# Nine short forks in TensorE's program instead of one long one, and a reordering of five engines around it

**Profile.** One profiled execution on the slowest core, in us unless ns is written; L12 is line 12 of the kernel. 1 busy time (PEld: TensorE's weight loads), 2 busy tenths in 40 slices (PEclk: granted clock), 3 DMA queues, 4 the chain that ended last, 5 costly groups with the idle time before them and its releaser, 6 DMA issues.

```text
span 81.3 us, 1755 instructions; the slowest of 8 cores (77.7 to 81.3 us)
## 1 busy us (share of the span) xinstructions
PE 72.0 (89%) x457; PEld 46.8 (58%) x457; DVE 57.0 (70%) x152; ACT 46.8 (58%) x96; POOL 24.5 (30%) x37
## 2 busy tenths in 40 slices
PE   4999889999980999999999999299999999999940
PEld 1353524464620574354445888197899897898820
DVE  0067857999589807406999999999797988934120
ACT  3303849984300199999997752403433499495920
POOL 5015539143000001200488434603913543220000
PEclk9999999999999579999999999965999999999998
DMA  0878899610100059920000000000000000000111
GB/s 0 246 135 219 267 380 318 222 66 4 16 4 0 8 189 260 370 93 0 0 4 8 0 0 0 0 0 8 0 0 0 0 0 4 0 8 4 65 65 65
DMA packets 3326, 6.15 MB, mean 76 GB/s; under 512 B 368, under 2 KB 1008, under 8 KB 3312
## 3 DMA queue, kind: packets, MB, share of 16 engines
q1 hardware_dynamic: 3168, 5.85, 23.4%
q10 hardware_dynamic: 144, 0.13, 0.5%
HBM read 5.59 MB, written 0.39 MB: 74 GB/s over the span
## 4 chain that ended last, share of the span: by engine, by line
PE 81%; issue 6%; DVE 4%; ACT 3%; POOL 2%; DVEq 0%; ACTq 0%; POOLq 0%
PE bank L1103 11%; PE bank L1104 11%; PE bank L1107 10%; PE bank L1190 9%; PE bank L1345 7%; PE bank L1112 7%; PE bank L1194 4%; PE bank L1242 3%; PE bank L1284 2%; PE bank L1249 2%; PE bank L1317 2%; POOL s_lo L385 2%; PE bank L1318 2%; PE bank L1324 2%; DVE wh_raw L802 1%
## 5 line engine op out<-in xcount | busy, mean ns | idle before, releaser
L374 POOL TENSOR_TENSOR rstd<-var_eps,minus_half 128x2 f32<-128x2 f32 x10 | 8.0, 801 | 13.1 <-DVE var_eps L748 13.1
L1104 PE MATMUL bank<-xin_hi,wh_lo 128*128 128x512 f16 (+1 forms) x32 | 10.4, 326 | 0.0
L1107 PE MATMUL bank<-xin_lo,wh_hi 128*128 128x512 f16 (+1 forms) x32 | 10.4, 326 | 0.0
L1103 PE MATMUL bank<-xin_hi,wh_hi 128*128 128x512 f16 (+1 forms) x32 | 10.4, 326 | 0.0
L380 POOL TENSOR_TENSOR xin_lo<-hs,xin_hi 128x256 f16<-128x256 f32 x4 | 3.4, 872 | 20.1 <-ACT xin_hi L509 20.1
L1112 PE MATMUL bank<-const-bfloat16-1.0 128*128 128x512 bf16 x17 | 6.6, 536 | 1.1 <-PEq L116 1.1
L385 POOL TENSOR_TENSOR s_lo<-wh_raw,s_hi 128x512 f16<-128x512 f32 x4 | 5.5, 1371 | 4.6 <-ACT s_hi L535 4.6
L522 ACT ACTIVATE z<-bank,lead_sb 128x512 f32<-128x512 f32 (+1 forms) x8 | 4.6, 577 | 3.6 <-PE bank L1107 3.5
L1103 PE MATMUL bank<-xm_hi,w_hi 128*128 128x256 f16 (+1 forms) x12 | 4.3, 361 | 2.5 <-issue 2.4
L794 DVE TENSOR_TENSOR_SCAN hs<-a,bb 128x512 f32<-128x512 f32 x4 | 5.8, 1450 | 0.0
L782 DVE SCALAR_TENSOR_TENSOR bb<-bank,bh,z 128x512 f32<-128x512 f32 (+1 forms) x8 | 4.8, 600 | 1.0 <-PE bank L1107 0.8
(11 more groups left out here) (138 smaller groups left out, 193.5 us busy)
## 6 DMA issues: line engine op xcount, KB each, us to landing
wz_raw<-wz SPq DMA_DIRECT2D x4, 256.0 KB, 5.9
wh_raw<-wh SPq DMA_DIRECT2D x2, 512.0 KB, 9.6
up_raw<-up SPq DMA_DIRECT2D x3, 256.0 KB, 4.8
dn_raw<-dn SPq DMA_DIRECT2D x3, 256.0 KB, 5.0
w_raw<-w SPq DMA_DIRECT2D x2, 256.0 KB, 5.6
mid_sb<-mid SPq DMA_DIRECT2D x1, 384.0 KB, 7.0
lead_sb<-lead SPq DMA_DIRECT2D x1, 274.0 KB, 3.4
lead_sb<-own SPq DMA_DIRECT2D x1, 256.0 KB, 5.4
```

What stands on the lines that cost most here:

```text
L374: nc.gpsimd.tensor_tensor(rstd[n][:, at], var_eps[n][:, at], minus_half[:, 0:len(tiles)], ALU.pow).then_inc(s_rstd[n], 1)
L1103: nc.tensor.matmul(psum, w_hi[n][:, block, w_cols], v_hi, start=first, stop=False)
L1104: nc.tensor.matmul(psum, w_lo[n][:, block, w_cols], v_hi, start=False, stop=False)
L1107: return nc.tensor.matmul(psum, w_hi[n][:, block, w_cols], v_lo, start=False, stop=final)
```

**Starting point.**

| what | value |
|---|---|
| time, median of 3 (lowest, highest) | 82.18 us (82.16, 82.81) |
| the profiled execution's own time | 82.81 us |
| span in the profile, slowest core (core 4) | 81.3 us |
| spans of the even cores 0, 2, 4, 6 | 80.0, 79.9, 81.3, 80.8 us |
| spans of the odd cores 1, 3, 5, 7 | 78.1, 78.8, 78.5, 77.7 us |
| core 4, busy: TensorE (PE), VectorE (DVE), ScalarE (ACT), GpSimd (POOL) | 72.0, 57.0, 46.8, 24.5 us |
| shares of the chain that ended last: PE, issue, DVE, ACT, POOL | 81%, 6%, 4%, 3%, 2% |
| silu table load of ScalarE in core 4 | 1.28 us from 28.19 us |
| first load behind the fork, `wo`, core 4 | issued at 28.22 us |

**Task.**

```python
mod = (silu(c) @ wmod)                       # per batch: sa, ca, ga, sb, cb, gb
h = layernorm(x) * (1 + ca) + sa             # x: 4 x 1024 x 128
# gated recurrence, width 512
x_in, x_skip = silu(h @ W1 + b1), silu(h @ W2 + b2)
z, h_t = sigmoid(x_in @ Wz + bz), x_in @ Wh + bh
hs[t] = (1 - z[t]) * hs[t-1] + z[t] * h_t[t] # a scan along the 1024 tokens
x = x + ga * ((x_skip + hs) @ Wo + bo)
h = layernorm(x) * (1 + cb) + sb
# experts: 8 of them, each for a fixed block of 256 tokens
xa = layernorm(h, g, b) @ attn_w + attn_b + h
y = gelu(xa @ w1[e] + b1[e]) @ w2[e] + b2[e]
x = x + gb * gelu(y @ next_w + next_b)
```

**Modification.** TensorE's two arms are cut into nine pieces each, and the program holds nine `If`/`Else` pairs in a row: `late_1` or `early_1`, then `late_2` or `early_2`, and so on. Within the pieces some products change places. ScalarE's even arm begins with an activation of one column that calls for the silu table, and then with the split of `up1`; its odd arm begins with the split of `up2`. The load of `wo` moves ahead of the fork, and the loads of the expert weights wait for no semaphore any more. Five of the even core's eight `s_lo` subtractions and all four of the odd core go from GpSimd to VectorE, the same work on another engine. In the odd arm nine filler matmuls (`keep_busy`, 512 columns each, whose result nobody reads) stand in the last chain. The orders of VectorE and ScalarE change to fit.

```diff
@@ -324,16 +324,14 @@
                 sp.dma_start(out_d[:, r.cols(p)], result[:, r.cols(p)]).then_inc(s_stored, 16)
 
             def early():
-                sp.wait_ge(s_skip_psum, 1)
-                for n in ("wo", "up0", "dn0", "up1", "dn1", "up2", "dn2"):
+                for n in ("up0", "up1", "up2", "dn0", "dn1", "dn2"):
                     load_weight(n)
                 store(EARLY, 0)
                 store(EARLY, 1)
                 sp.wait_ge(s_stored, 32)
 
             def late():
-                sp.wait_ge(s_xin_psum, J + 1)
-                for n in ("wo", "up2", "dn2"):
+                for n in ("up2", "dn2"):
                     load_weight(n)
                 store(LATE, 0)
                 sp.wait_ge(s_stored, 16)
@@ -352,6 +350,7 @@
             for k in range(2):
                 load_piece("wh", k)
             sp.dma_start(bo_rows, rows_d.broadcast_to([P, D])).then_inc(s_rows_in, 16)
+            load_weight("wo")
             odd = sp.partition_id() % 2
             with sp.If(odd == 1):
                 late()
@@ -398,14 +397,9 @@
                 mixed_low(r, 0, 0)
                 mixed_low(r, 0, 1)
                 mixed_low(r, 0, 2)
-                mixed_low(r, 0, 3)
-                mixed_low(r, 1, 0)
                 rsqrt(2, 0, r.parts[0])
                 rsqrt(2, 1, r.parts[1])
-                mixed_low(r, 1, 1)
                 rsqrt(3, 0, r.parts[0])
-                mixed_low(r, 1, 2)
-                mixed_low(r, 1, 3)
                 rsqrt(3, 1, r.parts[1])
                 rsqrt(2, 2, r.parts[2])
                 rsqrt(3, 2, r.parts[2])
@@ -416,10 +410,6 @@
                 own_low(1, N)
                 own_low(2, N)
                 own_low(3, N)
-                mixed_low(r, 0, 2)
-                mixed_low(r, 0, 3)
-                mixed_low(r, 0, 0)
-                mixed_low(r, 0, 1)
                 rsqrt(2, 0, r.parts[0])
                 rsqrt(2, 1, r.parts[1])
                 rsqrt(3, 0, r.parts[0])
@@ -576,13 +566,14 @@
 
             def early():
                 r = EARLY
+                load_table(ACT.Silu)
+                split_hi("up1")
+                block_skip_plane(0)
                 own_plane(0, SLOT)
-                block_skip_plane(0)
                 own_plane(1, SLOT)
                 block_skip_plane(1)
                 own_plane(2, SLOT)
                 block_skip_plane(2)
-                own_high(0, SLOT)
                 block_skip_plane(3)
                 own_plane(3, SLOT)
                 front_skip_plane(0)
@@ -591,40 +582,40 @@
                 front_skip_plane(3)
                 gate_plane(r, 0, 0)
                 output_weight_high()
+                load_table(ACT.Sigmoid)
+                own_high(0, SLOT)
+                gate_plane(r, 0, 1)
                 own_high(1, SLOT)
-                gate_plane(r, 0, 1)
+                gate_plane(r, 0, 2)
                 split_hi("up0")
                 own_high(2, SLOT)
-                load_table(ACT.Sigmoid)
                 own_high(3, SLOT)
-                gate_plane(r, 0, 2)
-                mixed_high(r, 0, 0)
...
@@ -642,46 +633,47 @@
 
             def late():
                 r = LATE
+                split_hi("up2")
                 own_plane(0, N)
                 own_plane(1, N)
+                own_plane(2, N)
                 last_skip_plane(0)
                 own_high(0, N)
+                last_skip_plane(1)
                 own_high(1, N)
-                own_plane(2, N)
                 own_plane(3, N)
-                last_skip_plane(1)
+                last_skip_plane(2)
                 own_high(2, N)
-                last_skip_plane(2)
+                own_high(3, N)
+                load_table(ACT.Silu)
                 last_skip_plane(3)
-                load_table(ACT.Sigmoid)
-                split_hi("up2")
-                own_high(3, N)
-                output_weight_high()
                 gate_plane(r, 0, 0)
                 gate_plane(r, 0, 1)
+                output_weight_high()
                 gate_plane(r, 0, 2)
                 gate_plane(r, 0, 3)
                 gate_plane(r, 1, 0)
+                load_table(ACT.Sigmoid)
...
@@ -802,6 +794,12 @@
                 nc.vector.scalar_tensor_tensor(out=sum_plane(r, u, j), in0=hs[:, j, tokens], scalar=UNSCALE,
                                                in1=skip[:, j, at], op0=ALU.mult, op1=ALU.add).then_inc(s_sum, 1)
 
+            def mixed_low(r, u, j):
+                dve.wait_ge(s_s_hi[j], u + 1)
+                at = sum_cols(r, u)
+                nc.vector.tensor_tensor(s_lo[:, j, at], sum_plane(r, u, j), s_hi[:, j, at], ALU.subtract
+                                        ).then_inc(s_s_lo[u][j], 1)
+
             def centred_attention():
                 dve.wait_ge(s_wa_mean, 1)
...
@@ -915,6 +913,7 @@
                 r = EARLY
                 gated_weight()
                 residual_rows(r)
+                split_lo("up1")
                 centred_attention()
                 driven(r, 0, 0)
                 split_lo("wo", wo_gated)
@@ -930,11 +930,11 @@
                 scanned(r, 0, 3)
                 driven(r, 1, 0)
                 summed(r, 0, 3)
-                split_lo("up1")
                 scanned(r, 1, 0)
-                split_lo("up0")
+                summed(r, 1, 0)
+                mixed_low(r, 0, 3)
                 driven(r, 1, 1)
-                summed(r, 1, 0)
+                mixed_low(r, 1, 0)
                 scanned(r, 1, 1)
                 residual1(r, 0)
@@ -950,35 +950,38 @@
                 modulated2(r, 0)
                 driven(r, 1, 2)
                 stats3(r, 0)
+                modulated2(r, 1)
+                moments3(r, 0)
                 scanned(r, 1, 2)
-                moments3(r, 0)
-                modulated2(r, 1)
                 variance3(r, 0)
+                next_bias_column(r)
+                stats3(r, 1)
                 driven(r, 1, 3)
-                next_bias_column(r)
+                summed(r, 1, 2)
+                attended(r, 0)
                 scanned(r, 1, 3)
-                summed(r, 1, 2)
+                moments3(r, 1)
                 summed(r, 1, 3)
-                attended(r, 0)
-                stats3(r, 1)
-                moments3(r, 1)
                 variance3(r, 1)
+                mixed_low(r, 1, 1)
+                mixed_low(r, 1, 2)
+                mixed_low(r, 1, 3)
                 attended_low(r, 0)
+                attended(r, 1)
                 residual1(r, 2)
-                attended(r, 1)
                 stats2(r, 2)
                 moments2(r, 2)
                 variance2(r, 2)
...
@@ -1391,39 +1398,51 @@
                 nc.tensor.matmul(bank[1][:, P:P + 1], raw["wa"][:, 0], cols[:, C_LB:C_LB + 1], start=True, stop=True
                                  ).then_inc(s_lb_psum, 1)
 
-            def early():
-                r = EARLY
+            def early_1():
                 own_plane(0, SLOT)
                 block_skip_plane(0)
                 own_plane(1, SLOT)
                 block_skip_plane(1)
                 block_skip_plane(2)
                 own_plane(2, SLOT)
+                own_plane(3, SLOT)
                 block_skip_plane(3)
-                own_plane(3, SLOT)
                 front_skip_plane(0)
                 front_skip_plane(1)
                 front_skip_plane(2)
                 front_skip_plane(3)
+
+            def early_2():
                 hidden_front(0, 2 * J)
                 mean_of_attention(2 * J)
                 hidden_front(1, 2 * J)
+
+            def early_3():
                 hidden_front(2, 2 * J)
+
+            def early_4():
+                r = EARLY
                 hidden_front(3, 2 * J)
                 gate_plane(r, 1, 0)
+
+            def early_5():
+                r = EARLY
                 hidden_plane(r, 1, 0)
+                output_high(r, 1, 0, 0)
                 gate_plane(r, 1, 1)
                 hidden_plane(r, 1, 1)
                 output_high(r, 0, 0, 0)
                 output_low(r, 0, 0, 0)
                 output_high(r, 0, 0, 1)
                 output_low(r, 0, 0, 1)
+
+            def early_6():
+                r = EARLY
                 output_high(r, 0, 0, 2)
+                output_low(r, 1, 0, 0)
                 output_low(r, 0, 0, 2)
                 output_high(r, 0, 0, 3)
                 output_low(r, 0, 0, 3)
...
+                attention(r, 0)
                 turn_h2(r, 1)
+                fold(r)
+                attention_turn(r, 0)
                 output_high(r, 2, 1, 0)
+                attention(r, 1)
                 output_low(r, 2, 1, 0)
                 output_high(r, 2, 1, 1)
+
+            def early_8():
+                r = EARLY
+                expand_high(r, 0, 0)
                 output_low(r, 2, 1, 1)
-                attention(r, 0)
-                fold(r)
-                attention_turn(r, 0)
-                attention(r, 1)
                 output_high(r, 2, 1, 2)
```

(213 more changed lines are left out.)

2 lines of the change are left out of this document (removed).

**Forecast.** The prediction took the even cores' TensorE stream and clock to set the end; its terms, 1.5 + 1 + 0.7 + 0.8 - 0.5 - 1 = 2.5 us gained, led to 79.6 us, range 77.8 to 82.6 us.

**Effect.** New time over old: 0.9668, so faster.

The changed kernel takes 79.5 us (median of 4 runs, 79.22 to 80.23), the kernel before 82.25 us beside it: a ratio of 0.9668, with a 95% interval of 0.9598 to 0.9738, so 3.3% faster. Medians are of all executions, while ratios leave out those in which the chip ran some cores slower than usual. The profiled execution took 79.27 us. Its even cores span 77.7, 76.8, 76.1 and 76.7 us, its odd ones 76.9, 75.6, 76.2 and 76.6 us.

A forecast was written before the change was run, and what follows sets the result against it.

The forecast's parts named there:

- The cause it named: At TensorE's fork, the even core's 2.42 us stall was read as its jump over the whole odd arm.
- The sum: For the even cores: 1.5 + 1 + 0.7 + 0.8 - 0.5 - 1 = 2.5 us gained.
- the first term: At the even cores' fork: 1.5 us of the 2.42 us stall back, and about 1 us of slow clock after it.
- The 1 us for eight further forks: On TensorE, eight further forks add instructions its queue mostly hides, costing 1 us in all.
- 1 us a fork, for 89 us in all: Each of nine jumps stalls the fetch, 1 us showing each: about 89 us; chance of slower by over 1% 0.16.
- The 0.7 and 0.8 us for `s_lo` and the clock in the middle, less 0.5: s_lo on VectorE and reordering give 0.7 us, plus 0.8 us of clock; VectorE's added subtractions take about 0.5 us back.
- Calling the silu table slack: ScalarE's early silu table load, 1.28 us spent with finished matmuls waiting, was taken as mostly slack.
- That the odd cores would not set the end: Odd cores end about 2 us earlier already, and fillers answer their 0.56 clock near the end, so they shouldn't set it.
- The freed loads were taken for slack: Loads that start earlier were taken as mostly slack, with no gain of their own in the sum.

**Why the prediction was right, and where its steps were off.**

The forecast was 79.6 us, faster; 79.5 us was measured (ratio 0.967). The cause it named carries the result, but several of its other terms were wrong. That the number came within 0.1 us is in part luck. The sum gave the even cores 2.5 us, and they gained 3.7 us on average in the profiled executions (80.5 to 76.8). The time fell by only 2.75 us, since the slowest of eight cores sets it, and that one spans 77.6 to 78.6 us in the four executions.

**The main cause is the length of TensorE's jump at the fork.** The even core's arm lay behind the odd core's whole arm, and TensorE stood for 1.8 to 2.6 us on the four even cores when it jumped there. With everything else changed but the arms left in one pair, the kernel took 83.67 us, 1.8% slower than before (1.004 to 1.032); with nine short pairs it takes 79.5. That is about 4.2 us for the short pairs in the changed kernel. Some 1.4 to 1.9 us of it go with loads that run around the long jump: with these held back the single pair took 82.29 us, and its ratio was 0.994 where it had been 1.018. On core 4 the stall went from 2.42 us to a gap of 0.35, and TensorE's busy time at 24 to 30 us from 3.58 to 5.65 us. With the two long arms exchanged in the kernel before, the stall went over to the odd cores (2.37 us on core 1), which then ended at 79.8 to 81.3 us, and the even ones at 78.1 to 79.3. These even cores, which then jumped over nothing, still had a gap of 0.37 to 0.38 us behind the first three products of their arm, where the 0.35 us stand, so the 0.35 us are not the short jump's. With a short first and a long second pair, core 4 stood for 3.33 us at the second. The profile's count of instruction fetches of core 4 (queue, packets, MB, share) fits, for one long pair and for nine, with everything else as changed:

```profile
q8 instruction: 6, 0.10, 0.7%
```

```profile
q8 instruction: 8, 0.13, 0.7%
```

With nine pairs the core fetches 0.13 MB, with one 0.10 MB. I read this as the fetch running on through the short arms that the core skips, where it leaves out a long one and has to start anew at a far address. That reading is argued from these counts; the stall's dependence on the jump is measured. The Trainium skill, in "Runtime: NRT & Kernel Launch", section "Instruction fetch mechanics", says that prefetch is purely sequential and that a taken branch out of the window at hand forces a fetch before the program goes on. The trace agrees: the long jump stalls for 1.8 to 2.6 us, and the nine short ones show no stall of their own.

**The size of the first term was right as a sum.** Predicted were 1.5 us of the stall and 1 us of slow clock for the even cores. With the nine short pairs put into the kernel before and nothing else changed, they went from 79.9 to 81.3 us down to 77.7 to 78.1, a mean of 2.6 us. Of that the stall gave 1.9 us (a mean of 2.25 us down to the gap of 0.39) and all the rest 0.7.

**The 1 us for eight further forks was wrong.** The odd cores of the changed kernel span 75.6 to 76.9 us with nine forks and 75.7 to 76.5 us with one in the profiled executions, and 76.6 and 76.3 us on average of all four executions each, a difference of 0.3 us. The feared 1 us a fork, for 89 us in all, did not come. It was argued with arms of some 3 us of work, but on core 4 nine arms fill about 49 us, so one has some 5.4 us.

**The 0.7 and 0.8 us for `s_lo` and the clock in the middle, less 0.5, did not come as forecast on core 4.** The forecast was that `s_lo` on VectorE, a new order and a clock that stays up would shorten the middle by 1 us. The clock did: at 54 to 60 us it is 1.00 where it was 0.76. But TensorE's wait for GpSimd's `s_lo` (1.1 us) became waits for `s_hi` (1.0), VectorE's `s_lo` (0.7) and a `bb` (0.6). From the first to the last `bb` (the input of VectorE's scan) it takes 23.7 us, where it took 24.2 before and 23.3 with the forks alone. VectorE is busy for 5.9 us or more of every 6 from 36 to 60 us. It is the limit there, and five more subtractions were given to it. Its scans also got longer, which nothing in the sum foresaw. Those of 512 columns take 1.21 us, but one that begins while GpSimd is at work takes 1.7 to 2.2 us. Two scans of the changed kernel, and GpSimd's work at the second (start us, us, engine):

```profile
37.19 1.21 DVE L786 TENSOR_TENSOR_SCAN hs<-a,bb 128x512 f32<-128x512 f32 x1
40.57 2.17 DVE L786 TENSOR_TENSOR_SCAN hs<-a,bb 128x512 f32<-128x512 f32 x1
```

```profile
40.10 3.60 POOL L384 TENSOR_TENSOR s_lo<-wh_raw,s_hi 128x512 f16<-128x512 f32 x2 [0.60 <-ACT s_hi L525]
```

The four scans take 6.3 us there and 5.8 before. In the kernel with a short first and a long second pair no scan began under GpSimd's work: the four took 4.85 us, and from the first to the last `bb` it was 22.3 us. The other even cores show the same. That GpSimd's work causes it is read from these coincidences and was not tried by itself.

**Calling the silu table slack was wrong once the stall was gone.** With the forks alone, ScalarE began its 1.28 us table load on core 4 at 25.58 us, only when the first bank for a silu was finished, and its first silu at 26.87. In the changed kernel the load ran at 22.13 us and the first silu at 25.18. The first `bb` is at 34.6 us in the one and 32.8 in the other, 1.8 us that take the place of the middle's missing gain. That the table causes all of it was not tried by itself. The lines of ScalarE, with the forks alone and then after (start us, us, instruction, idle before):

```profile
25.58 1.28 ACT L488 ACT_TABLE_LOAD   x1 [3.08 <-PE bank L1107]
...
26.87 0.47 ACT L488 ACTIVATE hs<-bank,lead_sb 128x256 f32<-128x256 f32 x1
```

```profile
22.13 1.28 ACT L446 ACT_TABLE_LOAD   x1
...
25.18 0.48 ACT L483 ACTIVATE skip<-bank,lead_sb 128x256 f32<-128x256 f32 x1 [0.38 <-PE bank L1114]
```

**That the odd cores would not set the end came true, but not by the 2 us that they ended earlier.** In three of the four executions of the changed kernel an even core ended last. With the forks alone the even cores ended at about 77.9 us and the odd ones at 78.1 to 78.7, and the time stopped at 81.0 us (ratio 0.983). The rest of the change brings the odd cores to 76.3 us on average and the time to 0.967. TensorE's 0.9 us wait for the first silu there is gone (the table load moved from about 25 us to 22), and the end's clock is up. How much the fillers do of this is open: without them the ratio was 0.955 (0.942 to 0.968), not separable from 0.967 (0.960 to 0.974).

**The freed loads were taken for slack, and are a cost as soon as the jump is long.** With one long pair, two even cores with loads still running at 22 to 24 us (DMA share 0.73 and 0.96) stood 4.15 and 3.6 us, the two with 0.15 and 0.30 stood 2.3 and 2.4. With the loads held until the jump was over all four stood 2.1 to 2.5 us, and the ratio fell from 1.018 to 0.994. Behind short arms the loads do no harm: core 0 of the changed kernel has a DMA share of 0.73 at 22 to 24 us and stands for 0.35 us. The loads are not all of it, though. At the long second of two pairs core 4 stood for 3.33 us with a DMA share of 0.04 and less, and why longer than the 2.3 to 2.5 us of the other three is open.

**What to carry to other kernels.**

Where cores share one program and fork by role, look at the role whose arm stands second: an "issue" gap of about 2 us at the fork was the jump here, and cutting both arms into many short pairs removed it at no visible price. Keep bulk loads away from a far jump, or make the jump short first. And once one role is freed, read the other role's end, and the engine whose wait had been hidden behind the stall, before adding up the gain.

**What the runs showed of the hardware.**

- Skipped short arms show no price: the 0.35 us at the first of nine forks stand there too (0.37 to 0.38 us) when the arm is not behind a jump, and core 4's waits show no later stall of TensorE without a releaser.
- A far jump on TensorE at the fork took 1.8 to 2.6 us of standing time where the DMA share at 22 to 24 us was 0.30 or less, and 3.6 to 4.15 us on the two cores whose 256 KB loads were still arriving then. As the second of two forks it took 2.3 to 3.3 us, on core 4 the 3.3 us with quiet queues.
- The same stall did not always cost the clock. With 2.42 us on core 4 the granted clock at 26 to 28 us was 0.55 in the kernel before and 1.00 with the changed kernel's single fork; after the 3.33 us of the long second fork it stayed 1.00.
- A scan of VectorE (128x512, fp32) took 1.21 us, and 1.69 to 2.17 us where it began while GpSimd was at work. This held for all sixteen such scans of the even cores in the kernel before and for all sixteen in the changed one.
